# A graph network: fill's products in fours between the sums, weights applied in four parts, gathers a pair earlier

### Which function is being tuned?

```python
def _fast_rgcn_layer(x, src, tgt, edge_type, W_r, root_r, bias_r):
    seg = tgt * R + edge_type
    msg = x[src]
    agg = segment_sum(msg, seg, num_segments=N * R).reshape(N, R, d)
    cnt = segment_sum(ones_like(edge_type), seg, num_segments=N * R).reshape(N, R, 1)
    agg = agg / clip(cnt, 1.0, None)
    out = einsum('nrd,rdo->no', agg, W_r)
    return out + x @ root_r + bias_r
```

### What was edited?

In the relation layers:

- The gathers of pair j wait for the sums of pair j-2 (tiles 0 and 1 for its gathered, 2 and 3 for its filled sums), so they run a pair further ahead; they no longer wait for fill.
- `fill` is split into six quads of four 32-column products and the spares. A quad stands ahead of each tile of the gathered sums and of the first two of the filled sums, the spares ahead of the third. Fill signals twice (`FILLS`), after quad 3 and after the spares.
- `take` copies 1024 columns at once after the first signal, then 512 columns and two pieces of 64 partitions after the second. The last slot tile now holds both halves in one set of columns (high in partitions 0 to 63, low in 64 to 127), so the filled sums need 13 products in place of 14, and `slot_keys` in the setup issues eight small products for that tile in place of five.
- The apply of a batch is split into four parts of four relations, one beside each pair of the next batch, with an accumulator bank for each batch of a turn. VectorE's adds stand between the two means of the fourth pair. The loop is rotated by half a turn: the first four pairs of a layer stand ahead of it, and the last two batches are applied undivided at the end of the layer.

In the GCN layers ScalarE copies the sums of the next group ahead of the present group's chain (its own semaphore `s_z`), and the exponential, the max and add, and the last scaling run in two parts of two and three blocks.

The core of the diff:

```diff
-                filled = turn * TP + (l * PAIRS + j + 1)
                 summed = turn * TURN + (MM0 + l * NG + 2 * j)
                 for k in range(GT):
                     if k == 0:
-                        held(e, s_ga, filled, passed)
+                        held(e, s_mm, summed - 3, passed)
                     elif k == 2:
-                        held(e, s_mm, summed - 1, passed)
+                        held(e, s_mm, summed - 2, passed)
...
-            def pairs_of(turn, pairs, ahead):
-                for j in range(pairs):
-                    if j < ahead:
-                        fill(turn, j + 1, PIECES * j)
-                    sums_gathered(turn, j)
-                    sums_filled(turn, j)
-                    if j % HALF == HALF - 1 or j == pairs - 1:
-                        apply(turn, j // HALF, 2 * (j % HALF + 1))
+            def pairs_of(turn, h, first, pairs, fills):
+                for j in range(h * HALF, h * HALF + pairs):
+                    for tile in range(GT):
+                        if fills:
+                            quad(turn, j + 1, tile)
+                        gathered(turn, j, tile)
+                    if h and fills:
+                        apply(turn, h - 1, BATCH, j % HALF)
+                    for tile in range(SLOT_TILES):
+                        if fills and tile < 2:
+                            quad(turn, j + 1, GT + tile)
+                        elif fills and tile == 2:
+                            spares(j + 1, PIECES * (j - first))
+                        filled(turn, j, tile)
...
+            def quad(turn, j, c):
+                if c == 0:
+                    e.wait_ge(s_pl[slot], ...)
+                    e.wait_ge(s_gv, at * TAKES + 1)
+                elif c == 4:
+                    e.wait_ge(s_gv, at * TAKES + TAKES)
+                for b in range(4 * c, 4 * c + 4):
+                    m = e.matmul(...)
+                if c == 3:
+                    m.then_inc(s_ga, 1)
...
             def take(turn, j):
-                held(e, s_ga, at + 1, passed)
+                held(e, s_ga, at * FILLS + 1, passed)
                 held(e, s_mm, turn * TURN + (l * NG + 2 * j + MM0 - 2), passed)
-                for b in range(3):
-                    e.activation(t.smsg[:, q, 2 * b:2 * b + 2]..., p.psum[:, GATHER + b, :], ACT.Copy).then_inc(s_gv, 1)
+                e.activation(t.smsg[:, q, 0:4]..., p.psum[:, GATHER:GATHER + 2, :]..., ACT.Copy).then_inc(s_gv, 1)
+                held(e, s_ga, at * FILLS + 2, passed)
+                e.activation(t.smsg[:, q, 4:6]..., p.psum[:, GATHER + 2, :], ACT.Copy).then_inc(s_gv, 1)
+                for half in range(2):
+                    e.activation(t.smsg[2 * CAP * half:2 * CAP * half + 2 * CAP, q, SLOT_TILES - 1, 0, :],
+                                 p.psum[0:2 * CAP, GATHER + 3, half * RF:(half + 1) * RF], ACT.Copy).then_inc(s_gv, 1)
...
                 mean(l, turn, 2 * j)
+                if h and j % HALF == HALF - 1:
+                    adds(l, turn, h - 1, BATCH)
                 mean(l, turn, 2 * j + 1)
...
+            means(l, 0, 0, HALF, HALF)
             with e.Fori(0, TURNS) as i:
-                for h in range(2):
-                    means(l, i, h, HALF, TP)
-                    adds(l, i, h, BATCH)
+                means(l, i, 1, HALF, TP)
+                means(l, i, 2, HALF, TP + HALF)
+            means(l, TURNS, 1, RP - HALF, 0)
+            adds(l, TURNS, 0, BATCH)
+            adds(l, TURNS, 1, REST - BATCH)
```

and in the GCN layers:

```diff
+        def sums(i, k):
+            held(e, s_pr, i * KH + k + 1, passed)
+            e.activation(zt[:, k, :], got, ACT.Copy).then_inc(s_z, 1)
...
             for i in range(GROUPS):
+                early = i + 1 < GROUPS and (KH == 1 or i + 2 < GROUPS)
+                if early:
+                    sums(i + 1, 0)
                 group(i, stays and i == GROUPS - 1)
```

More of the change, by code:

```diff
@@ L887, in slot_keys @@
                 e.matmul(at[:, c:c + 1], t.valued[:, c * P:c * P + P], t.ones_h, start=True, stop=True)
[L888 to L893, removed]
+            for half in range(2):
+                to = at[2 * CAP * half:2 * CAP * half + 2 * CAP, last:last + 1]
+                e.matmul(to[CAP:2 * CAP], t.valued[:, LAST_AT:LAST_AT + CAP], t.ones_h, start=True, stop=True)
+                for s in range(PIECES):
+                    g0 = SPARE_AT if s == 0 else LAST_AT + s * CAP
+                    m = e.matmul(to[0:CAP], t.valued[:, g0:g0 + CAP], t.ones_h, start=(s == 0), stop=(s == PIECES - 1))
             m.then_inc(s_km, 1)
@@ L1136, in _ @@
         e.sem_inc(s_tb)
-        def group(i, in_place):
[L1139 to L1144, removed]
+        def sums(i, k):
+            if k == 0 or not fast:
+                held(e, s_wm, i + 1, passed)
+            held(e, s_pr, i * KH + k + 1, passed)
+            at = 1024 * (k if KH == 2 or not fast else i % 2)
+            got = bank[:, at:at + GN] if fast else t.sums[:, k, bass.ds(i * GN, GN)]
+            e.activation(zt[:, k, :], got, ACT.Copy).then_inc(s_z, 1)
+        def group(i, in_place):
             held(e, s_tb, i * per_dummy + 1, passed)
@@ L1152, in group @@
                 held(e, s_vq, i * NV + 4, passed)
-                e.activation(ex, ex, ACT.Exp).then_inc(s_a, 1)
-                held(e, s_vq, i * NV + 5, passed)
+                for a, z in PARTS:
+                    e.activation(ex[:, a:z, :], ex[:, a:z, :], ACT.Exp).then_inc(s_a, 1)
                 if not in_place:
@@ L1189, in _ @@
         e.sem_inc(s_vq)
-        per = (2 + GB + 1 + 2 * GB + 1 + 5 + GB + 3) if last else (2 + GB + 2 * GB + 1 + GB + 5 + GB + 3 + GB + GB)
+        per = (2 + GB + 1 + 2 * GB + 1 + 5 + GB + 3) if last else (2 + GB + 2 * GB + 1 + GB + 5 + GB + 4 + GB + GB)
         def group(i, in_place):
@@ L1937, in apply, with gathered @@
-            def apply(turn, h, groups):
-                e.wait_ge(s_ev, turn * TURN + (EV0 + l * NG + h * BATCH + groups))
-                e.wait_ge(s_ad, turn * TURN + (AD0 + l * NG + (h - 1) * BATCH))
+            def gathered(turn, j, tile):
+                if tile == 0:
+                    e.wait_ge(s_got[j % TP], turn * (16 * GT) + got(l, j % TP, j // TP))
+                    e.wait_ge(s_oh, turn * (TP * HOT_PAIR) + ((l * PAIRS + j) * HOT_PAIR + GT))
+                    e.wait_ge(s_ev, turn * TURN + (l * NG + 2 * j + EV0 - 1))
+                for half in range(2):
+                    m = e.matmul(p.psum[:, 0, 0:KEYS], t.msg[:, j % TP, tile, half, :], t.oh[:, j % 2, tile, :],
+                                 start=(tile == 0 and half == 0), stop=(tile == GT - 1 and half == 1))
+                if tile == GT - 1:
+                    m.then_inc(s_mm, 1)
@@ new lines, in filled @@
+            def filled(turn, j, tile):
+                if tile == 0:
+                    e.wait_ge(s_gv, turn * (TAKES * TP) + (TAKES * (l * PAIRS + j + 1) + 1))
+                    e.wait_ge(s_oh, turn * (TP * HOT_PAIR) + ((l * PAIRS + j) * HOT_PAIR + HOT_PAIR))
+                    e.wait_ge(s_ev, turn * TURN + (l * NG + 2 * j + EV0))
+                elif tile == 4:
+                    e.wait_ge(s_gv, turn * (TAKES * TP) + TAKES * (l * PAIRS + j + 2))
+                for half in range(2 if tile < SLOT_TILES - 1 else 1):
+                    m = e.matmul(p.psum[:, 1, 0:KEYS], t.smsg[:, j % 2, tile, half, :], t.soh[:, j % 2, tile, :],
+                                 start=(tile == 0 and half == 0), stop=(tile == SLOT_TILES - 1))
+                if tile == SLOT_TILES - 1:
+                    m.then_inc(s_mm, 1)
```

137 lines of the change are left out of this document (67 added, 70 removed).

### Where does the old version spend its time?

How to read it: one execution, slowest core, us unless ns; L and a number is a source line. 1 busy time by engine, 2 the same in 40 slices (tenths; PEclk the granted TensorE clock), 3 DMA queues, 4 the chain that set the end, 5 groups by cost and what they waited for, 6 DMA issues and landing times.

```text
span 4107.7 us, 80589 instructions
## 1 busy us (share of the span) xinstructions
PE 2913.0 (71%) x25480; PEld 1925.6 (47%) x25481; DVE 2245.2 (55%) x7967; ACT 1310.4 (32%) x3058; POOL 1219.0 (30%) x1251
## 2 busy tenths in 40 slices
PE   3214676677799898677777777777777777777777
PEld 1112333333455554455555555555555545555555
DVE  6667888885634433345445544544554444444454
ACT  0315777775322210222222223222222222222221
POOL 1020000000000000345545543544554445444454
PEclk8557888888899999899999999999999889989999
DMA  0001010001101011543333334333333333333332
GB/s 21 0 23 52 34 38 34 36 36 52 52 20 46 14 57 49 157 116 103 101 114 102 102 95 125 102 105 108 103 104 111 97 111 100 116 100 101 114 103 74
DMA packets 164628, 320.93 MB, mean 78 GB/s; under 512 B 33105, under 2 KB 127676, under 8 KB 154924
## 3 DMA queue, kind: packets, MB, share of 16 engines
q1 hardware_dynamic: 123532, 231.88, 18.2%
q0 software_dynamic: 40992, 87.70, 8.2%
HBM read 274.51 MB, written 44.96 MB: 78 GB/s over the span
## 4 chain that ended last, share of the span: by engine, by line
PE 25%; issue 10%; DVE 9%; DMA 9%; POOL 5%; another core or an unknown queue 1%; DVEq 1%; ACT 0%; SPq 0%; POOLq 0%; ACTq 0%
DMA arena<-pair,arena 9%; PE psum L1922 8%; PE psum L1933 8%; PE psum L1942 6%; POOL arena L1846 5%; DVE arena L2090 4%; DVE arena L2086 3%; DVE arena L2123 1%; DVE arena L2096 1%; PE psum L1903 1%; PE psum L1911 1%; PE psum L1880 0%; DVEq L2123 0%; PE psum L1981 0%
## 5 line engine op out<-in xcount | busy, mean ns | idle before, releaser
L1846 POOL DMA_INDIRECT arena<-pair,arena x1212 | 1166.8, 963 | 1271.0 <-PE psum L1911 679.4
L2034 ACT ACTIVATE arena<-psum 128x512 f16<-128x512 f32 x909 | 477.2, 597 | 1659.8 <-PE psum L1911 1104.6
L1922 PE MATMUL psum<-arena 128*128 128x320 f16 x2424 | 449.4, 336 | 539.9 <-DMA arena<-pair,arena 288.8
L2096 DVE SCALAR_TENSOR_TENSOR arena<-psum,arena,work 128x320 f32<-128x320 f32 x606 | 329.7, 548 | 735.8 <-PE psum L1933 335.4
L1933 PE MATMUL psum<-arena 128*128 128x320 f16 x4242 | 688.2, 318 | 0.0
L1922 PEld LDWEIGHTS psum<-arena 128*128 128x128 f16 x2424 | 233.6, 106 | 720.2 <-issue 578.5
L1933 PEld LDWEIGHTS psum<-arena 128*128 128x128 f16 x4242 | 445.0, 105 | 207.7
L1090 PE MATMUL psum<-arena,h 128*128 128x512 f16 x1750 | 489.4, 385 | 23.7 <-ACT work L1144 15.5
L2090 DVE TENSOR_SCALAR arena<-arena 128x320 f16<-128x320 f16 x2121 | 485.0, 297 | 0.0
L1942 PE MATMUL psum<-arena 128*128 128x160 f32 (+1 forms) x2496 | 358.2, 302 | 50.5 <-issue 33.5
L1091 PE MATMUL psum<-arena,h 128*128 128x128 f16 x1750 | 387.2, 221 | 0.0
(11 more groups left out here) (260 smaller groups left out, 3305.7 us busy)
## 6 DMA issues: line engine op xcount, KB each, us to landing
work<-winv SPq DMA_DIRECT2D x75, 1280.0 KB, 6.2
arena<-pull SPq DMA_DIRECT2D x303, 224.0 KB
pull<-rows SPq DMA_DIRECT2D x101, 224.0 KB
arena<-pair,arena POOLq DMA_INDIRECT x1212
h<-work SPq DMA_DIRECT2D x12, 640.0 KB, 3.3
h<-h POOLq DMA_DIRECT2D x12, 640.0 KB, 7.4
pair<-arena SPq DMA_DIRECT2D x12, 256.0 KB
x_pad<-arena SPq DMA_DIRECT2D x1, 1600.0 KB, 7.4
```

The source lines that it names most:

```text
L1846: e.indirect_dma_start(out=t.msg[:, j, k].rearrange("p h f -> p (h f)"), out_offset=None, in_=d[f"pair_{l}"].rearrange("n h f -> n (h f)") ...
L1922: m = e.matmul(p.psum[:, 0, 0:KEYS], t.msg[:, j, tile, half, :], t.oh[:, j % 2, tile, :], start=(tile == 0 and half == 0), stop=(tile == G ...
L2034: e.activation(t.smsg[:, q, 2 * b:2 * b + 2].rearrange("p k h f -> p (k h f)"), p.psum[:, GATHER + b, :], ACT.Copy).then_inc(s_gv, 1)
L2096: e.scalar_tensor_tensor(t.agg[h][:, :, k % BATCH, :], p.psum[:, k % 2, 0:KEYS].rearrange("p (r w) -> p r w", r=REL), t.back[:, l:l + 1], ...
```

### How long did it take before?

| | us |
|---|---|
| median of 3 runs | 4123.81 (4097.98 to 4126.85) |
| the profiled execution's own time | 4109.45 |
| its span, first to last instruction | 4107.7 |
| GCN layers, about | 1000 to 1625 |
| relation layers | 1684 to 2470, 2498 to 3284, 3308 to 4095 |

### Faster or slower?

The kernel now needs 5.5% less time.

The changed kernel takes 3889.17 us (median of 8 runs, 3882.85 to 3896.5) where the kernel before takes 4114.46 in the same comparison: a ratio of 0.945, 95% interval 0.9435 to 0.9471. That is 225 us less. The forecast was 3765, so the direction and the range of 3600 to 4030 hold, and the gain came to about two thirds of the size. The narrower band of 3630 to 3850, which the prediction gave for its own mechanism, does not hold the result. The profiled execution has a span of 3871.5 us and took 3873 us, 236 under the profiled execution of before.

The account below looks back on a forecast made before the run. Gather latency, not work, was taken to bound a pair. With TensorE pacing at 6.73 us a pair, relation layers save 315 us and GCN layers 30: 4109 - 315 - 30 = 3764, rounded 3765 us, range 3600 to 4030.

Parts of the forecast that it names:

- The narrower band of 3630 to 3850: Whole kernel: range if TensorE paces at 6.3 to 7.0 us a pair, given 60%, likeliest 3765 us.
- Part 1, the loop opens and TensorE becomes the bound: Relation layers: gathers one pair earlier remove all of TensorE's 2.33 us idle per pair; the fullest engine then decides.
- the signs that were named: Relation layers, if right: 640 to 710 us each, TensorE over 85% busy, form switches 0.20 to 0.23 us, gathers early.
- Part 2, the sum of 6.27 us: TensorE's work per relation pair: sums 2.86, apply 1.11, fill 0.68, spares 0.33, seven round trips between forms 1.29 us.
- the rival of the full drain: TensorE's form switches each wait 0.163 us for the last product's end: pair 7.77 us, total 4010 to 4065; 13%.
- Part 2, the clock: Relation layers: TensorE's granted clock taken as 0.96, making a pair 6.27/0.96 = 6.53 us.
- Part 2, the stall behind winv: Relation layers: gathers behind the winv transfer land late, taken as 0.8 us a batch, 0.2 a pair.
- the bound of 1.7: Most a batch would wait behind winv: landing after 6.36 us, about 4.7 left before use, so up to 1.7 us.
- Part 3, the new waits: Relation layers: waits on ScalarE's copy, VectorE's adds and SyncE's pulls stay hidden; adds uncovered would cost 0.6 us a pair.
- Part 4, the GCN layers: GCN layers: copying the next group's sums early saves 30 us of TensorE's waits, at least 15.5, at most 54.
- slot_keys at nothing: Setup: 14 rather than 11 small matmuls cost nothing behind TensorE's 194.7 us wait for VectorE; uncovered, 51 us.
- The rival of the late signal: Relation layers: fill's signal to ScalarE's copy stays held, quad 0 0.55 us late, pair 7.3 us, total 3925; 12%.

Follow-up runs that it names:

- the version with one block: The changed kernel with fill's quads and spares in one block ahead of the gathered sums: 3779.3 us, ratio 0.921; with winv in pieces 3724.5 us.
- the version with half the gathers: Fill in one block, winv in pieces, two of four gathers per pair left out: 3282.9 us, ratio 0.7995; with memsets in their place 3285.4 us.

### Why was the prediction right or wrong, point by point?

- **Part 1, the loop opens and TensorE becomes the bound:** right. Ordinary pairs run without a wait, and TensorE is busy 93%. Without the lookahead 182 us are lost (in the version with one block). Of the signs that were named, one missed: a layer was to last 640 to 710 us, and it lasts some 721.
- **Part 2, the sum of 6.27 us:** 6.46 were measured, 0.19 more, some 57 us in three times 100 pairs. Changes of form were mis-sized: into fill it is 0.23 us as read from the earlier trace rows, but out of a quad 0.22, and the two sums of a tile stand 0.15 apart instead of 0.136. Seven blocks (6.46) against one (5.13, in the version with half the gathers) make 1.33/6 = 0.22 for a round trip, where the forecast had 0.184. The Trainium skill, "TensorEngine Tiling (Array Packing)", section Key Properties, has the tiling mode's change drain TensorE; this trace agrees in kind, with 0.11 us a switch. A drain to the end of the last product would be 0.163 a switch, so the rival of the full drain fell.
- **Part 2, the clock:** the forecast took 0.96 and so 0.26 us a pair, some 26 us a layer; it was 0.98, some 14 us in 710, and 1.00 where the stalls were taken away. This erred the other way, by some 36 us in three layers.
- **Part 2, the stall behind winv, "I take 0.8 a batch":** this is the step that failed by most. The mechanism was right, the size was not: 1.9 us a batch on the mean, 2.18 in the rows above, over the bound of 1.7. I had subtracted the slack of 4.7 us from a landing of 6.36; the gather starts 3.9 us (1810.93 to 1814.81) ahead of its pair. The forecast had 0.2 x 96 x 3 = 58 us for it in all, and 137 us were waited, 79 more. With the half clock behind it, taking it away gave 128 us.
- **How the misses add up:** 57 for the changes of form and 79 for winv, less 36 for the clock and 19 for the GCN part (below), are 81 of the 108 us between the forecast (3765) and the profiled execution (3873); the other 27 are not taken apart. The median of 3889 lies another 16 us higher.
- **Part 3, the new waits:** right. The copy is late by up to 2 us, and TensorE's quads wait 2.1 us in all for it in the relation layers.
- **Part 4, the GCN layers:** 30 forecast; 49 by the trace, of which 37 to 42 are the GCN part by the run that undoes it. The waits went as said: 28.3 us at the weight product came down to 9.6, 10.7 to 6.9, and the 15.9 ahead of the adjacency's products to 0.3. Against them stands a wait for the transfer of h in the first stretch, 19.0 us where it was 7.8. Not counted was the clock, 0.96 before and 1.00 now in the stretch from 1130 to 1480; by an estimate that is 350 x 0.04 = 14 us there. The rows that answer to the earlier trace rows, of 1000:1130 and of 1130:1480:

```profile
L1091 PE MATMUL psum<-arena,h 128*128 128x512 f16 x337 | 96.3, 391 | 19.0 <-DMA h<-h 19.0
...
L1103 PE MATMUL psum<-wts,work 128*128 128x256 f32 x50 | 14.0, 434 | 9.6 <-DVEq L1217 9.6
```

```profile
L1091 PE MATMUL psum<-arena,h 128*128 128x512 f16 x1083 | 295.6, 379 | 0.3 <-DMA h<-h 0.3
...
L1103 PE MATMUL psum<-wts,work 128*128 128x256 f32 (+1 forms) x220 | 49.6, 382 | 6.9 <-issue 6.9
```

- **slot_keys at nothing:** no cost is seen. With the new slot_keys and the old GCN layers the first filled sum starts 4 us earlier than in the kernel before (1689.7 against 1693.5), by one execution of each.
- **The rival of the late signal:** the signal is late, but it does not decide the change. The rival had the copy end 6.8 us into the pair; the late one above ends at 2612.45 + 1.02 = 2613.47, 4.97 us into it, and quad 0 of the next pair follows at 2614.96. In the versions with one block late signals stand in most pairs. So, as I read it, the seven blocks, which cost 1.3 us a pair on TensorE, buy signals in time, and little of the 1.3 us is left to win without them (3725 against 3761 us, with winv in pieces).

### What carries over to other kernels?

Opening a latency loop by one stage of lookahead gives what the fullest engine leaves, and no more; sum that engine's work with every change of form in it. Then look for the one large transfer that runs beside the latency-bound ones: in pieces it was worth 128 us, more than half of what the whole change gave. A part that is slower in one setting can be faster in another (the divided apply: 50 us lost beside the large transfer, 133 won without it), so undo parts again after each stall that is removed.

### What did the runs show of the hardware that I had not expected?

TensorE's completion signals can reach the other engines late while indirect gathers follow each other closely: products that ended at 2429.57 and before 2428.4 were seen by VectorE and ScalarE only at 2432.59, 2.2 us after the start of the last gather, and TensorE stood inside a block of products that wait for nothing. Not every signal is late: filled sums that ended at 2427.29 were seen at 2427.33, though a gather had started at 2426.34. With half the gathers the pair ran at TensorE's own 5.13 us, and memsets on GpSimd in their place changed nothing (3285 against 3283 us). Whether the gathers' descriptors, their transfers or something else of theirs holds the signals is open.
